# Routing arithmetic of VectorE in another form and place, and the slot counts in six later products

## The diff under test

The subtraction `gap` is dropped: ScalarE takes the exponential with one logit as its bias, in two operations. The logarithm of k's and v's mean squares is split, and v's half stays in PSUM, so that `log_norms` reads one operand from PSUM. The reciprocal writes straight into `rows`, so the copy of `p_one` is dropped. On VectorE the one-hot operations and the sums move behind the residual, `log_norms` directly behind the last scan, and `log_sigmoid` ahead of `places`. On PE the slot counts are made in six products instead of eleven, and stand behind two expansions of v and two reductions instead of ahead of them; the transposes of x move behind these, and wait for `logsum_ready`.

```diff
--- before.py
+++ after.py
@@ -88,7 +88,7 @@
         sq_kv = sb("sq_kv", [P, 2 * T])
         sq_q = sb("sq_q", [P, 2, T])
         qT = sb("qT", [P, 2, T])
-        log_kv = sb("log_kv", [P, 2 * T])
+        log_k = sb("log_k", [P, T])
         log_sum, r_kv = sb("log_sum", [P, T]), sb("r_kv", [P, T])
         kT = sb("kT", [P, 2, T])
 
@@ -110,7 +110,7 @@
         top_i = sb("top_i", [P, TT, 8], u32)
         base = sb("base", [P, TT, TOP_K])
         end = sb("end", [P, TOP_K])
-        gap, e_gap, e_sum, p_one = (sb(n, [P, TT]) for n in ("gap", "e_gap", "e_sum", "p_one"))
+        e_gap, e_sum = (sb(n, [P, TT]) for n in ("e_gap", "e_sum"))
         hot = sb("hot", [P, TT, 3, EXPERTS], bf16)
         hots = sb("hots", [P, 3, EXPERTS], bf16)
         seen = sb("seen", [P, 3, EXPERTS], bf16)
@@ -156,7 +156,7 @@
             "xn_ready xT_ps xnT_ready zg_ps kv_ps q_ps gate ls_ready a_ready sig_ready silu_ready sqkv_ready sqq_ready "
             "q_ready vhi_ready vlo_ready means_ps logkv_ready logsum_ready r_ready k_ready vE_ps kv_done scan_done qs_done red_done "
             "osq_ready den_ps r_o rsilu_ready y_ready x1_ps x1_ready ln2_stats ln2 shift_ready xn2_ready "
-            "x2T_ps x2T_ready lg_ps top hot_ready hots_ready base_ready gap_ready egap pos_ps pos_read route p_chain "
+            "x2T_ps x2T_ready lg_ps top hot_ready hots_ready base_ready egap pos_ps pos_read route p_chain "
             "seen_ready rows_ready slot_ready sent "
             "xe0 xe1 w1_0 w1_1 w2_0 w2_1 xeT_ps xhi_ready xlo_ready w1hi_ready w1lo_ready h_ps relu_done hsq_done ye_ps y_out spread0 spread1 tagged cleared "
             "mix_in0 mix_in1 mix_in2 mix_in3 pair_sum mixed stored"
@@ -457,7 +457,8 @@
                 act.wait_ge(S["means_ps"], q + 1)
                 if since(q, 1):
                     act.wait_ge(S["logsum_ready"], q)
-                nc.scalar.activation(log_kv[:, :], FA, ACT.Ln, bias=eps_rms[:, 0:1]).then_inc(S["logkv_ready"], 1)
+                nc.scalar.activation(log_k[:, :], FA[:, 0:T], ACT.Ln, bias=eps_rms[:, 0:1]).then_inc(S["logkv_ready"], 1)
+                nc.scalar.activation(FA[:, T:2 * T], FA[:, T:2 * T], ACT.Ln, bias=eps_rms[:, 0:1]).then_inc(S["logkv_ready"], 1)
 
             def norm_kv(q):
 
@@ -507,8 +508,10 @@
                 nc.scalar.copy(xn2T[:, :], TA[:, T:2 * T]).then_inc(S["x2T_ready"], 1)
 
             def exp_gap(q):
-                act.wait_ge(S["gap_ready"], q + 1)
-                nc.scalar.activation(e_gap[:, :], gap[:, :], ACT.Exp).then_inc(S["egap"], 1)
+                act.wait_ge(S["top"], q * 2 + 1)
+                for t in range(TT):
+                    nc.scalar.activation(e_gap[:, t:t + 1], top[:, t, 0:1], ACT.Exp, bias=top[:, t, 1:2],
+                                         scale=-1.0).then_inc(S["egap"], 1)
 
             first_norms(0)
 
@@ -664,10 +667,10 @@
 
             def log_norms(q):
 
-                dve.wait_ge(S["logkv_ready"], q + 1)
+                dve.wait_ge(S["logkv_ready"], (q + 1) * 2)
                 if since(q, 1):
                     dve.wait_ge(S["r_ready"], q)
-                nc.vector.tensor_tensor(log_sum[:, :], log_kv[:, 0:T], log_kv[:, T:2 * T], ALU.add).then_inc(S["logsum_ready"], 1)
+                nc.vector.tensor_tensor(log_sum[:, :], FA[:, T:2 * T], log_k[:, :], ALU.add).then_inc(S["logsum_ready"], 1)
 
             def norm_k(q, b):
 
@@ -740,9 +743,6 @@
                 for t in range(TT):
                     last = nc.vector.max_index(top_i[:, t, :], top[:, t, :], LG[:, t * EXPERTS:(t + 1) * EXPERTS])
                 last.then_inc(S["top"], 1)
-
-            def logit_gap(q):
-                nc.vector.tensor_tensor(gap[:, :], top[:, :, 1], top[:, :, 0], ALU.subtract).then_inc(S["gap_ready"], 1)
 
             def one_hot(q):
 
@@ -765,12 +765,12 @@
 
 
             def sum_of_two(q):
-                dve.wait_ge(S["egap"], q + 1)
+                dve.wait_ge(S["egap"], (q + 1) * TT)
                 nc.vector.tensor_scalar(e_sum[:, :], e_gap[:, :], 1.0, None, ALU.add).then_inc(S["p_chain"], 1)
 
-            def chance(q):
+            def chance(q, b):
                 dve.wait_ge(S["p_chain"], q * 2 + 1)
-                nc.vector.reciprocal(p_one[:, :], e_sum[:, :]).then_inc(S["p_chain"], 1)
+                nc.vector.reciprocal(rows[:, b, :, 0, C], e_sum[:, :]).then_inc(S["p_chain"], 1)
 
 
             def own_place(q, b):
@@ -778,15 +778,15 @@
                 dve.wait_ge(S["pos_ps"], q + 1)
                 nc.vector.tensor_tensor(hot_pos[:, :, :, :], POS.rearrange("p (t k e) -> p t k e", t=TT, k=3),
                                         hot[:, :, :, :], ALU.mult).then_inc(S["pos_read"], 1)
-                dve.wait_ge(S["p_chain"], q * 2 + 2)
-                nc.vector.tensor_copy(rows[:, b, :, 0, C], p_one[:, :]).then_inc(S["rows_ready"], 1)
-                nc.vector.tensor_copy(rows[:, b, :, :, C + 1].bitcast(i32),
-                                      token_ids[:, bass.ds(q * TT, TT), :]).then_inc(S["rows_ready"], 1)
 
             def places(q, b):
                 dve.wait_ge(S["pos_read"], q + 1)
                 nc.vector.tensor_reduce(place[:, :, :], hot_pos[:, :, :, :], AX.X, ALU.add).then_inc(S["route"], 1)
-                nc.vector.tensor_tensor(rows[:, b, :, 1, C], e_gap[:, :], p_one[:, :], ALU.mult).then_inc(S["rows_ready"], 1)
+                nc.vector.tensor_copy(rows[:, b, :, :, C + 1].bitcast(i32),
+                                      token_ids[:, bass.ds(q * TT, TT), :]).then_inc(S["rows_ready"], 1)
+
+                dve.wait_ge(S["p_chain"], q * 2 + 2)
+                nc.vector.tensor_tensor(rows[:, b, :, 1, C], e_gap[:, :], rows[:, b, :, 0, C], ALU.mult).then_inc(S["rows_ready"], 1)
                 dve.wait_ge(S["hots_ready"], q + 1)
                 nc.vector.tensor_tensor(seen[:, :, :], seen[:, :, :], hots[:, :, :], ALU.add).then_inc(S["seen_ready"], 1)
                 dve.wait_ge(S["route"], q * 4 + 1)
@@ -813,24 +813,22 @@
                     best_index(s - 2)
                 if within(s, SEQS):
                     key_value(s, b, 2)
-                if within(s - 2, SEQS):
-                    logit_gap(s - 2)
-                    one_hot(s - 2)
                 if within(s - 1, SEQS):
                     gate_o(s - 1, o)
-                if within(s - 2, SEQS):
-                    sum_of_two(s - 2)
-                    add_hot(s - 2)
                 if within(s, SEQS):
                     scan(s, b, 2)
-                if within(s - 2, SEQS):
-                    chance(s - 2)
-                if within(s, SEQS):
                     key_value(s, b, 3)
                 if within(s - 1, SEQS):
                     residual(s - 1, o)
+                if within(s - 2, SEQS):
+                    one_hot(s - 2)
+                    sum_of_two(s - 2)
+                    add_hot(s - 2)
+                    chance(s - 2, b)
                 if within(s, SEQS):
                     scan(s, b, 3)
+                if within(s + 1, SEQS):
+                    log_norms(s + 1)
                 if within(s - 1, SEQS):
                     second_stats(s - 1)
                 if within(s - 2, SEQS):
@@ -838,13 +836,12 @@
                 if within(s - 1, SEQS):
                     second_mean(s - 1)
                 if within(s + 1, SEQS):
-                    log_norms(s + 1)
+                    log_sigmoid(s + 1)
                 if within(s - 2, SEQS):
                     places(s - 2, b)
                 if within(s - 1, SEQS):
                     second_shift(s - 1)
                 if within(s + 1, SEQS):
-                    log_sigmoid(s + 1)
                     norm_k(s + 1, o)
                     key_value(s + 1, o, 0)
                     silu_gate(s + 1, o)
@@ -941,7 +938,7 @@
 
                 pe.wait_ge(S["xn_ready"], q * TT + TT)
                 if since(q, 1):
-                    pe.wait_ge(S["logkv_ready"], q)
+                    pe.wait_ge(S["logsum_ready"], q)
                 for t in range(TT):
                     last = nc.tensor.transpose(FA[:, t * P:(t + 1) * P], xn[:, t, :], ident[:, :])
                 last.then_inc(S["xT_ps"], 1)
@@ -1041,16 +1038,17 @@
 
                 pe.wait_ge(S["hot_ready"], q + 1)
                 pe.wait_ge(S["seen_ready"], q + 1)
-                W = 3 * EXPERTS
-                for t in range(TT):
-                    at, behind = POS[:, t * W:(t + 1) * W], POS[:, t * W + 2 * EXPERTS:(t + 1) * W]
-                    nc.tensor.matmul(at, before[:, :], hot[:, t, :, :], start=True, stop=False)
-                    for u in range(t):
-                        nc.tensor.matmul(at, ones16[:, :], hot[:, u, :, :], start=False, stop=False)
-                    nc.tensor.matmul(behind, ones16[:, :], seen[:, 0, :], start=False, stop=False)
-                    for u in range(TT):
-                        nc.tensor.matmul(behind, ones16[:, :], hot[:, u, 0, :], start=False, stop=False)
```

(38 more changed lines are left out.)

## What the kernel has to compute

```python
# attention, per sequence
q, k, v = rmsnorm(x @ Wq), rmsnorm(x @ Wk), rmsnorm(x @ Wv)
gt = log_sigmoid(x @ Wgt) / 16
S_t = exp(g_t) * S_{t-1} + k_t^T v_t;  o_t = q_t @ S_t
x = x + (silu(x @ Wg) * rmsnorm(o)) @ Wo
# experts
logits = layernorm(x) @ w_g.T
top_logits, top_idx = jax.lax.top_k(logits, 2)
router_probs = jax.nn.softmax(top_logits, axis=-1)
pos = jnp.cumsum(one_hot in the order of choice, then of token, axis=0)
rank = sum((pos - 1) * one_hot);  valid = rank < capacity
# the rows go to buf[top_idx, rank]; squared relu between two products of each expert;
# x + the two results, weighted by router_probs
```

## The kernel as it stood

| | before |
|---|---|
| median of 3 runs | 243.46 us (242.88 to 244.19) |
| profiled execution | 241.29 us, span of the core 239.4 us |
| mean granted TensorE clock | 0.923 |
| busy: PE, VectorE (DVE), ScalarE (ACT), GpSimd (POOL) | 187.0, 173.7, 115.7, 125.8 us |
| VectorE busy from 80 to 104 us | 23.64 of 24 us |
| GpSimd busy from 80 to 104 us | 17.86 of 24 us |

### Its profile

One profiled execution on the slowest core, in us unless ns is written; L12 is line 12 of the kernel. 1 busy time (PEld: TensorE's weight loads), 2 busy tenths in 40 slices (PEclk: granted clock), 3 DMA queues, 4 the chain that ended last, 5 costly groups with the idle time before them and its releaser, 6 DMA issues.

```text
span 239.4 us, 4216 instructions
## 1 busy us (share of the span) xinstructions
PE 187.0 (78%) x1167; PEld 159.8 (67%) x1167; DVE 173.7 (73%) x546; ACT 115.7 (48%) x289; POOL 125.8 (53%) x134
## 2 busy tenths in 40 slices
PE   6769999978798787897942795999998999997100
PEld 4357877756676656665732583999998999996100
DVE  4599899989999999998955400866865866854135
ACT  4658789576565865646062301735435426411000
POOL 8006563558586584957663560044744765756600
PEclk9979999999999999997796579999999999999855
DMA  3899910000000000001000104314524524210187
GB/s 101 286 261 205 314 41 0 0 20 30 1 33 11 22 22 0 33 15 33 11 22 22 49 33 122 99 47 143 175 72 127 167 57 159 73 36 27 40 282 244
DMA packets 24960, 20.58 MB, mean 86 GB/s; under 512 B 2320, under 2 KB 21408, under 8 KB 24944
## 3 DMA queue, kind: packets, MB, share of 16 engines
q1 hardware_dynamic: 22560, 15.89, 24.4%
q0 software_dynamic: 2384, 4.50, 5.6%
HBM read 10.34 MB, written 10.56 MB: 87 GB/s over the span
## 4 chain that ended last, share of the span: by engine, by line
PE 29%; DVE 26%; issue 18%; DMA 14%; ACT 5%; POOL 3%; SPq 2%; DVEq 1%; POOLq 1%; ACTq 0%
PE bank L1132 11%; PE wide L1120 9%; DMA xe<-slots 7%; DVE state L696 6%; DVE wide L685 3%; DVE gap L745 3%; DMA slots<-rows,slot 2%; DMA xall<-L_attn_x 2%; PE bank L1107 2%; POOL slots L328 2%; PE wide L1017 2%; DMA picked<-chosen 2%; PE bank L966 1%; DVE x L922 1%; DVE x L708 1%
## 5 line engine op out<-in xcount | busy, mean ns | idle before, releaser
L356 POOL DMA_INDIRECT chosen<-y,tags x40 | 42.0, 1049 | 40.2 <-DVE y L888 33.2
L305 POOL TENSOR_TENSOR qs<-state,qT 128x512 f32<-128x512 f32 x32 | 40.9, 1278 | 33.3 <-DVE state L696 33.1
L328 POOL DMA_INDIRECT slots<-rows,slot x32 | 31.6, 987 | 19.0 <-issue 8.2
L696 DVE TENSOR_TENSOR_SCAN state<-decay,wide 128x512 f32<-128x512 f32 x32 | 38.6, 1207 | 0.6 <-ACT decay L422 0.5
L1132 PE MATMUL bank<-w,h 128*128 128x128 f32 x320 | 37.1, 275 | 1.7 <-issue 1.7
L1132 PEld LDWEIGHTS bank<-w,h 128*128 128x128 f32 x320 | 36.6, 192 | 1.9 <-issue 1.9
L1004 PE MATMUL wide<-qs,pick 128*128 128x256 f32 x128 | 34.3, 400 | 1.7 <-POOL qs L305 1.6
L871 DVE TENSOR_TENSOR h<-h_relu 128x640 f32<-128x640 f32 x32 | 26.4, 826 | 4.0 <-ACT h_relu L579 3.5
L1004 PEld LDWEIGHTS wide<-qs,pick 128*128 128x128 f32 x128 | 22.7, 193 | 8.7 <-POOL qs L305 5.5
L579 ACT ACTIVATE h_relu<-wide 128x640 f32<-128x640 f32 x32 | 22.1, 706 | 10.5 <-PE wide L1120 8.3
L888 DVE TENSOR_SCALAR y<-bank,tags 128x128 f32<-128x128 f32 x40 | 13.4, 347 | 18.3 <-PE bank L1132 18.3
(11 more groups left out here) (141 smaller groups left out, 385.6 us busy)
## 6 DMA issues: line engine op xcount, KB each, us to landing
slots<-empty_rows SPq DMA_DIRECT2D x8, 325.0 KB, 9.0
xe<-slots SPq DMA_DIRECT2D x8, 325.0 KB, 3.1
w<-L_ffn_c_fc SPq DMA_DIRECT2D x8, 256.0 KB, 3.6
w<-L_ffn_c_proj SPq DMA_DIRECT2D x8, 256.0 KB
picked<-chosen SPq DMA_DIRECT2D x4, 512.0 KB, 5.2
chosen<-zero_rows SPq DMA_DIRECT2D x7, 256.0 KB, 7.0
out<-x SPq DMA_DIRECT2D x4, 256.0 KB, 2.5
chosen<-y,tags POOLq DMA_INDIRECT x40
```

The costliest lines, as they stand in the source:

```text
L305: nc.gpsimd.tensor_tensor(qs[:, j % 2, :].rearrange("p (e t) -> p e t", e=2), state[:, j % 2, :].rearrange("p (e t) -> p e t", e=2), qT[:, ...
L328: nc.gpsimd.indirect_dma_start(out=slots, out_offset=bass.IndirectOffsetOnAxis(ap=slot[:, b, t, c:c + 1].bitcast(u32), axis=0), in_=rows[: ...
L356: nc.gpsimd.indirect_dma_start(out=chosen, out_offset=bass.IndirectOffsetOnAxis(ap=tags[:, b, j, 1:2].bitcast(u32), axis=0), in_=y[:, b, j ...
L696: nc.vector.tensor_tensor_scan(state[:, j % 2, :], decay[:, b, :], VE[j % 2], 0.0, ALU.mult, ALU.add).then_inc(S["scan_done"], 1)
```

## Forecast, written ahead of the run

VectorE was taken to set the pace at 14.26 us a turn; -2.0 + 1.2 + 0.7 + 0.5 = +0.4 us, by six turns +2.4 us, less about 1 us in the first turns: 245.0 us, range 239.0 to 249.5.

## On the chip

The edit cost 2.5% of the run time.

The changed kernel takes 249.33 us (median of 4 runs, 248.10 to 250.99) against 243.36 us of the kernel before, timed beside it (4 runs). The ratio is 1.0246, with an interval of 1.0177 to 1.0315: slower by about 6 us. The profiled execution took 248.83 us, its span is 247.0 us, and its granted clock 0.92 against 0.923.

What follows compares the result with a forecast made beforehand.

Steps and rivals of the forecast that it cites:

- three new waits: VectorE's turn: waits for counts (1.2 us), `r_silu` (0.7) and one-hots (0.5) take back most or all of 2.0 us saved.
- the place of the slot counts on PE: PE, behind the last scan's expansion and a reduction: counts near 92.5, VectorE wants them at 91.3, stall about 1.2 us.
- The wait of the one-hots: VectorE, behind the residual: one-hots read SBUF alone and meet GpSimd's third product, 0.3 to 1.2 us, 0.5 in the sum.
- The step on GpSimd: Slot numbers about 0.9 us later delay GpSimd's dispatches and `r_silu` as much; VectorE waits some 0.7 us.
- The first turns: Start of the sequence loop, where there is no routing: about 1 us won.
- the forecast of +0.4 us a turn: VectorE's turn: -2.0 saved, +1.2 counts, +0.7 `r_silu`, +0.5 one-hots; by six turns +2.4 us.
- strongest case for the other side: GpSimd not late, one-hots slip past its product: each turn gains about 0.8 us, 238.5 us; faster overall had 0.33.

Runs made afterwards that it cites:

- the arithmetic alone: Kernel before without `gap` and the copy of `p_one`, exponential in two ScalarE operations, reciprocal straight into `rows`, order otherwise kept: 242.94 us, ratio 0.990.

## Afterwards

### Why the prediction was right on the direction and too low on the size

The prediction said slower, 245.0 us, as three new waits would eat what the two dropped operations save; measured were 249.33 us. A turn is one pass of the sequence loop, from a scan to the same scan of the next sequence.

**The main cause is the place of the slot counts on PE.** The prediction had VectorE wait 1.2 us a turn for them, since they stand behind an expansion of v that needs the last scan, and behind a reduction. Right, but for five turns instead of six: the trace after shows a wait of 1.12 us, 5.6 us in all. With the counts alone put ahead of that expansion the changed kernel took 244.46 us, level with the kernel before at 244.56 us (ratio 1.0001); and PE's part of the change alone made the kernel before take 248.67 us against 244.89 us. So the place of the counts is 3.8 us of the 6.0 us on the one kernel and 4.9 us on the other.

**Why nothing was won beside it.** The prediction held that `gap` (1.20 us) and the copy of `p_one` (0.94 us) are long because they wait until GpSimd lets go of SBUF. Right: with the arithmetic of the change alone the turn stayed at 14.25 us, and the one-hots (1.45 us) and the copy of `token_ids` (0.95 us) took over both waits. In the changed kernel the copy's wait is gone, since the counts keep VectorE away until the product is over, and `gap`'s wait has become the one-hots'. With the one-hots' numbers and the sum placed in PSUM, and the counts early, the pair took 0.26 us during the product and the kernel 238.07 us. In the Trainium skill, the page "SBUF — State Buffer", section "Who interferes with whom", says that a VectorE instruction with two SBUF inputs contends with a GpSimd instruction that reads SBUF, and that the ports which the two share are an exclusive lock. The traces agree: in the changed kernel `yT`, with one operand in PSUM, took 0.42 us at 89.81, inside GpSimd's product of 89.73 to 91.01, while the pair of one-hots, with both in SBUF, took 1.46 us at the next product. The page "VectorE: DVE Perf Modes" of the Trainium skill, section "Mode 2×_2P — use both read ports for one tensor", says that a `tensor_scalar` can read one SBUF tensor by both ports; by the section "What auto-detection actually checks" of the same page the source and the destination must both be in SBUF for it. That fits `e_sum`, which with its result in SBUF was held up to 2.03 us, to the end of a product, when the routing operations stood behind the third scan, and ran in 0.16 us during a product with its result in PSUM.

**The wait of the one-hots was mis-sized.** The prediction gave 0.3 to 1.2 us and put 0.5 us into the sum. GpSimd's third product starts at 92.22, and the one-hots at 92.19 have to wait for all of it: up to `base` the pair holds 1.38 us instead of 0.19, so 1.19 us in a full turn, 0.7 us more than in the sum. Not every turn is full (the pair takes 0.76, 1.46, 1.47, 1.46, 0.72 and 1.44 us): in all the pair is held about 5.7 us where the sum had 3.0 us, so 2.7 us of what is missing from the forecast.

**The step on GpSimd failed.** The prediction had VectorE wait 0.7 us a turn for `r_silu`, as slot numbers and dispatch come later. `r_silu` was ready at 89.77 and VectorE took it up at 89.81; all such waits together are 1.1 us. GpSimd was late, but VectorE was late by as much. In its place ScalarE held the turn: `zg_ls`, VectorE's log-sigmoid, now goes ahead of the routing, so only `kT`, one product of k and v and `silu` lie between `ln_shift` and the first scan, while ScalarE in that time still makes two normed rows before the sigmoid and the decays. `silu` waits 0.23 us and the scan 0.28 us, and with the hand-overs the stretch from `kT` to the first scan grew from 1.46 to 2.16 us. From `ln_shift` to that scan it is 2.29 us against 2.35 us before, so taking the 0.6 us of `zg_ls` out of that stretch won nothing. The stretch from `kT` is 1.45 us in both runs that keep VectorE's order, the arithmetic alone and PE's part alone, and 2.15 us in the changed kernel with the counts early. That the order of `zg_ls` is the cause is read from these traces; it was not moved alone. That this wait has the size of the one forecast for GpSimd is chance.

**The first turns gave nothing.** The prediction took 1 us off for them. Instead the fourth scan of the first sequence and the first scan of the second are 4.51 us apart (23.24 to 27.75) against 3.51 us (22.77 to 26.28). PE's part alone has the same 4.52 us (22.91 to 27.43), and the arithmetic alone 3.51 us. No counts are made there yet, so the later transposes of x are what is left of PE's part: the first transposes of that stretch start at 25.95 instead of 23.16, and ScalarE's copy of them stands ahead of its sigmoid. About 0.6 us of this comes back at the next scan, 2.05 us later instead of 2.68 us.

In sum the forecast of +0.4 us a turn was +1.34 us measured in a full turn: the counts were right, the one-hots' wait 0.7 us too small, and the wait for ScalarE took the place and the size of that for GpSimd; the rest, about 0.3 us, was not traced. The prediction's strongest case for the other side, only the count stall left, was priced at 238.5 us; by its own terms, 0.8 us less in each of six turns and 1 us in the first ones, it comes to 237.7 us.

### What to carry to other kernels

A tiny operation that takes as long as another engine's work, and ends with it, is probably a wait. Here it was, and dropping it handed the wait to the next operation that could be held: two dropped operations of 1.20 and 0.94 us left the turn at 14.25 us. Ask which operand makes it wait, and move that operand (here to PSUM: 244.46 to 238.07 us) or look where the whole group will fall, and not its first operation alone: moved ahead of the product, the one-hots took 0.25 us, but an operation behind them was held for up to 2.03 us and the kernel took 255.51 us. And before a product is put later on an in-order engine, look at what stands in front of it there: six products that take 0.3 us held VectorE for 1.12 us a turn, because a wait for VectorE's own last scan stood ahead of them.

### What the runs showed that was not expected

With the routing operations directly behind the third scan, `e_sum`, a sum over two numbers per partition with its input and its result in SBUF, was held for 2.03 us: from 0.70 us before GpSimd's product began until its end, while GpSimd was still sending rows (93.65 to 94.66). One-hots and `base`, with two SBUF inputs, had run at 0.25 and 0.16 us in that same sending. This is no trait of `e_sum`: one turn earlier in the same run `e_sum` ran through and `hots`, with two SBUF inputs, was held, again from before the product (GpSimd sent rows from 77.22, the product ran from 78.27 to 79.56):

```profile
77.57 0.16 DVE L769 TENSOR_SCALAR e_sum<-e_gap 128x2 f32<-128x2 f32 x1
77.64 1.97 DVE L764 TENSOR_TENSOR hots<-hot 128x24 bf16<-128x24 bf16 x1
```

In the kernel before, `e_sum` and `hots` ran in 0.15 us each at 87.19 and 87.26 while GpSimd sent rows from 86.81, with the third scan not yet begun. In the two turns here the third scan had ended at 93.83 and at 77.41, and the first operation held began 0.16 and 0.23 us after that. So the product, which needs that scan, could already have been queued behind the sending; that it holds VectorE from there on fits all three cases, but was only argued.
